# Attention of a hybrid block: earlier turning, split signals for keys and scores, and another place for one narrow sum

**Profile.** One profiled execution on the slowest core, in us unless ns is written; L12 is line 12 of the kernel. 1 busy time (PEld: TensorE's weight loads), 2 busy tenths in 40 slices (PEclk: granted clock), 3 DMA queues, 4 the chain that ended last, 5 costly groups with the idle time before them and its releaser, 6 DMA issues.

```text
span 1535.4 us, 27205 instructions
## 1 busy us (share of the span) xinstructions
PE 1396.1 (91%) x10501; PEld 953.1 (62%) x10541; DVE 1105.6 (72%) x3074; ACT 692.0 (45%) x1295; POOL 398.3 (26%) x586
## 2 busy tenths in 40 slices
PE   3499999999899998999988999999989999889998
PEld 2266667566665666666665666666666666666665
DVE  2766876768666696667966687777876779666785
ACT  3134554345434454336534365434543455433652
POOL 2031430224211251203502044021421125120340
PEclk9699999999999999999999999999999999999999
DMA  7000000000000000000000000000000000000000
GB/s 209 8 1 1 2 8 8 1 1 2 8 8 0 1 2 8 8 1 1 2 7 8 1 1 1 15 1 1 1 8 8 1 1 1 8 8 1 1 1 8
DMA packets 21425, 13.97 MB, mean 9 GB/s; under 512 B 8080, under 2 KB 20160, under 8 KB 21296
## 3 DMA queue, kind: packets, MB, share of 16 engines
q1 hardware_dynamic: 17136, 7.30, 1.9%
q10 hardware_dynamic: 3664, 3.55, 0.8%
q0 software_dynamic: 496, 1.37, 0.3%
HBM read 10.11 MB, written 2.10 MB: 8 GB/s over the span
## 4 chain that ended last, share of the span: by engine, by line
PE 78%; DVE 13%; ACT 3%; issue 2%; DMA 0%; POOL 0%; SPq 0%; DVEq 0%; POOLq 0%
PE PS L769 10%; PE PS L580 9%; PE PS L848 7%; PE PS L582 7%; PE PS L581 7%; PE PS L843 6%; PE PS L899 4%; PE PS L542 3%; PE PS L878 3%; PE PS L760 2%; PE PS L888 2%; PE PS L634 2%; PE PS L827 2%; PE PS L607 2%; PE PS L835 1%
## 5 line engine op out<-in xcount | busy, mean ns | idle before, releaser
L769 PE MATMUL PS<-wdT,region 128*128 128x128 f32 x1152 | 163.7, 286 | 12.0 <-DVE region L1447 9.0
L769 PEld LDWEIGHTS PS<-wdT,region 128*128 128x128 f32 x1152 | 138.7, 191 | 48.6 <-DVE region L1447 20.6
L1042 ACT ACTIVATE region<-PS 128x512 f32<-128x512 f32 x144 | 86.1, 598 | 140.0 <-PE PS L582 139.8
L848 PEld LDWEIGHTS PS<-Wst,region 128*64 128x64 f32 x1792 | 95.5, 136 | 84.9 <-issue 42.5
L1447 DVE TENSOR_TENSOR region<-region,PS 128x512 f32<-128x512 f32 x128 | 87.9, 687 | 63.2 <-PE PS L760 63.2
L848 PE MATMUL PS<-Wst,region 128*64 128x128 f32 x1792 | 122.6, 279 | 0.0
L1078 ACT ACTIVATE region<-PS 128x512 f32<-128x512 f32 x128 | 76.4, 597 | 100.5 <-PE PS L848 100.4
L1439 DVE TENSOR_TENSOR region<-region,PS 128x512 f32<-128x512 f32 x144 | 97.9, 680 | 28.3 <-ACT region L1042 27.0
L1610 POOL TENSOR_TENSOR region<-region,s 128x512 f32<-128x512 f32 x64 | 66.7, 1043 | 197.2 <-DVE s L1514 197.2
L1476 DVE TENSOR_REDUCE var<-region 128x8 f32<-128x512 f32 x128 | 86.9, 679 | 42.0 <-ACT region L1078 42.0
L843 PE MATMUL PS<-Est,sum 128*128 128x512 f32 x224 | 115.0, 595 | 0.0
(11 more groups left out here) (309 smaller groups left out, 3353.1 us busy)
## 6 DMA issues: line engine op xcount, KB each, us to landing
x<-L_attn_a_x SPq DMA_DIRECT2D x16, 128.0 KB, 2.8
out<-region SPq DMA_DIRECT2D x16, 128.0 KB, 2.5
region<-L_attn_b_wq ACTq DMA_DIRECT2D x1, 512.0 KB, 5.1
region<-L_ffn_Wg SPq DMA_DIRECT2D x1, 512.0 KB, 5.7
region<-L_ffn_Wu SPq DMA_DIRECT2D x1, 512.0 KB, 14.8
region<-L_attn_b_wk ACTq DMA_DIRECT2D x1, 512.0 KB, 7.7
region<-L_ffn_Wd SPq DMA_DIRECT2D x1, 512.0 KB, 21.5
region<-L_attn_b_wv ACTq DMA_DIRECT2D x1, 512.0 KB, 10.4
```

The source lines that it names most:

```text
L769: last = pe.matmul(PS[:, 0, c * P:(c + 1) * P], hid[k][:, c * P:(c + 1) * P], wdT[:, order[k], :], start=(k == 0 and c == 0), stop=(k == B ...
L848: last = pe.matmul(o[b * CHUNK:(b + 1) * CHUNK, h * P:(h + 1) * P], xT[:, hp, a:a + CHUNK], Wst[:, b, hp, :], start=False, stop=True, skip ...
L1042: act.activation(sg[k % 3], PS[:, 2 + k % 2, :], ACT.Silu).then_inc(S["sg_ready"], 1)
```

**Timings so far.**

| | us |
|---|---|
| median of 3 runs | 1529.56 |
| lowest, highest | 1524.48, 1535.84 |
| the profiled execution | 1537.28 |
| its span in the profile | 1535.4 |
| TensorE (PE) busy | 1396.1 (91%) |
| VectorE (DVE) busy | 1105.6 (72%) |
| ScalarE (ACT) busy | 692.0 (45%) |
| GpSimd (POOL) busy | 398.3 (26%) |
| mean granted clock of TensorE | 0.972 |

**Computes.**

```python
def _L0_attn_a_ref(x, Wqk, bqk, Wgate, bgate, Wproj, bproj):
    ...
    windows = jnp.array([max(4, BLOCK_SIZE // 2 ** h) for h in range(H)], dtype=jnp.int32)
    qk = x @ Wqk + bqk
    q, k = jnp.split(qk, 2, axis=-1)
    v = k
    ...
    mask = (j <= i)[None] & (j > i - windows[:, None, None])
    att = jnp.einsum('bhtd,bhsd->bhts', q, k) * (1.0 / math.sqrt(D))
    att = jnp.where(mask[None], att, -jnp.inf)
    att = jax.nn.softmax(att, axis=-1)
    out = jnp.einsum('bhts,bhsd->bhtd', att, v)
    combined = out.transpose(0, 2, 1, 3)
    gates = jax.nn.softmax(x @ Wgate + bgate, axis=-1)
    gated = (combined * gates[..., None]).reshape(Bx, Tx, C)
    return gated @ Wproj + bproj
```

**Patch.** The keys of the first batch are signalled twice, after four heads and after five. The scores are signalled in two parts for each batch, and the maxima begin with the first part. The fourth narrow sum stands ahead of the second maxima. The turning of the second batch's wide result stands ahead of the wait for the narrow sums, with three filler matmuls behind it in place of two, and the wait for the first `heads_ready` is dropped.

```diff
@@ PER_PAIR
-        ... "kw_ready": 1, ...
+        ... "kw_ready": 2, ...
-        ... "s_ps": 2, ...
+        ... "s_ps": 4, ...
@@ by_token(k)
                     if k == 1:
-                        pe.wait_ge(S["kw_ready"], at("kw_ready", 1))
+                        pe.wait_ge(S["kw_ready"], at("kw_ready", 2))
@@ scores(b)
                     part(PS[:, 0, :], lower, q0, kk[:, 0:4, 0:P])
-                    part(PS[:, 1, :], upper, q1, kk[:, 0:2, :])
+                    part(PS[:, 1, :], upper, q1, kk[:, 0:2, :]).then_inc(S["s_ps"], 1)
+                    if b == 0:
+                        pe.wait_ge(S["kw_ready"], at("kw_ready", 2))
                     part(PS[:, 3, 0:P], lower, q0, kk[:, 4, 0:P])
                     part(PS[:, 2, :], upper, q1, kk[:, 2:4, :])
                     part(PS[:, 3, P:3 * P], lower, q1, kk[:, 4, :]).then_inc(S["s_ps"], 1)
@@ attention, TensorE
                 weighted(1)
                 keep_clock(4, 2)
+                turned(1)
+                keep_clock(0, 3)
                 pe.wait_ge(S["narrow_out"], at("narrow_out", 2))
-                turned(1)
-                pe.wait_ge(S["heads_ready"], at("heads_ready", 1))
-                keep_clock(0, 2)
                 pe.wait_ge(S["heads_ready"], at("heads_ready", 2))
                 for k in range(2):
                     out_transposed(k, 0)
@@ attention, VectorE
-                last.then_inc(S["kw_ready"], 1)
+                    if h >= 3:
+                        last.then_inc(S["kw_ready"], 1)
 
                 def maxima(b):
-                    dve.wait_ge(S["s_ps"], at("s_ps", b + 1))
+                    dve.wait_ge(S["s_ps"], at("s_ps", 2 * b + 1))
                     m = rowmax[:, b, :, WIDE * HD:WIDE * HD + WIDE]
                     dve.reduce_max(m[:, 0, 0:4], PS[:, 0, :].rearrange("p (h n) -> p h n", n=P), AX.X)
                     dve.reduce_max(m[:, 1, 0:2], PS[:, 1, :].rearrange("p (h n) -> p h n", n=TOKENS), AX.X)
+                    dve.wait_ge(S["s_ps"], at("s_ps", 2 * b + 2))
                     dve.reduce_max(m[:, 1, 2:4], PS[:, 2, :].rearrange("p (h n) -> p h n", n=TOKENS), AX.X)
...
                 gate_maxima()
+                scored = mark(narrow_scores(3))
                 maxima(1)
-                scored = mark(narrow_scores(3))
                 narrow_maxima(scored)
                 max_row(1)
```

More of the change, by code:

```diff
@@ L495, in hybrid_block @@
         "xb_ready": 3, "xn_ready": 16, "xnT_ps": 4, "xnT_ready": 4, "xnT_parts": 3, "ln_var": 5, "ln_std": 5,
-        "kw_ps": 2, "qw_ps": 1, "qw_ready": 1, "kw_ready": 1, "kw2_ready": 1, "tok_ps": 4, "tok_ready": 4, "v_ready": 2,
+        "kw_ps": 2, "qw_ps": 1, "qw_ready": 1, "kw_ready": 2, "kw2_ready": 1, "tok_ps": 4, "tok_ready": 4, "v_ready": 2,
         "gate_arg": 1, "gate_exp": 1, "gate_ready": 1, "qk_ready": 4, "narrow_arg": 1, "narrow_exp": 1, "narrow_ready": 1,
-        "weights_ready": 2, "narrow_out": 2, "s_ps": 2, "max_ready": 2, "maxT_ps": 2, "maxT_ready": 2, "sT_ps": 4, "probT_ready": 4, "pv_ps": 2, "wideT_ready": 4, "turned": 2,
+        "weights_ready": 2, "narrow_out": 2, "s_ps": 4, "max_ready": 2, "maxT_ps": 2, "maxT_ready": 2, "sT_ps": 4, "probT_ready": 4, "pv_ps": 2, "wideT_ready": 4, "turned": 2,
         "heads_ready": 2, "outT_ps": 2, "outT_ready": 2, "proj_ps": 2, "x_new": 4,
```

**Predicted.** The prediction took the chain of waits through TensorE and VectorE in attention as the bound. Order 2.1 us plus clock 1.1 us a pair made 3.2 us, times eight 26 us, so 1504 us, range 1491 to 1517.

**Effect.** The edit saved 1.0% of the run time.

| | before, us | after, us |
|---|---|---|
| median of 6 runs | 1527.03 | 1513.49 |
| lowest, highest | 1523.40, 1535.84 | 1512.60, 1517.45 |
| span of the profiled execution | 1535.4 | 1513.7 |
| mean granted clock of TensorE | 0.972 | 0.982 |

The ratio is 0.9896 with a 95% interval of 0.986 to 0.9932: about 1% faster (the two medians alone give 0.9911), inside the forecast range of 1491 to 1517 us and above its centre of 1504 us. The two spans differ by 21.7 us, more than the medians with 13.5 us, because the profiled execution of before took 1537.28 us, longer than each of its six runs in the table. So lengths inside a pair are read from the traces, and totals from the runs.

The account below looks back on a forecast made before the run.

Parts of the forecast that it names:

- The order of the work: Attention: three shortened waits between TensorE and VectorE, together about 2.1 us a pair, 17 us over eight pairs.
- The first scores: Attention: the first score product needs four VectorE key copies, not five, and starts about 0.46 us earlier.
- The fourth narrow sum: Attention: 0.44 us sum fills VectorE's idle 0.57 us before the second maxima; narrow chain some 0.5 us earlier.
- The turning ahead of the wait: End of attention: turned while VectorE sums, its 1.08 us wait and a filler vanish; transposes near 283.7 instead of 285.43.
- the second step: Attention: VectorE's idle 0.57 us takes the fourth narrow sum; TensorE's wait for the lowered queries shrinks by some 0.35 us.
- the third: End of attention: turning while VectorE sums; with the narrow chain 0.5 us earlier, transposes start 1.7 us earlier.
- The clock: Attention after the shorter idle stretch: full clock gives about 2.2 us more; half expected, 1.1 us a pair.
- gap of 1.30 us: Precedent from elsewhere, followed by clock 0.53, though later; grounds for expecting half the clock gain after about 1.4 us idle.
- a clock that holds: Case for the whole kernel: 1495 us if TensorE's clock holds.
- one that falls as before: Case for the whole kernel: 1512 us if TensorE's clock falls as before.
- The way to slower: Attention: fourth narrow sum waits for GpSimd, delays second maxima 0.5 us, clock falls; about 1534 us. Slower by over 1%: 0.03.

**Why the prediction was right in direction and too large in size.**

**The cause.** The kernel became faster, from 1527.03 to 1513.49 us, because TensorE and VectorE wait less for each other in the attention of each of the eight pairs of batches. With fillers (matmuls whose result nobody reads) added that keep TensorE's granted clock at 1.00 in both kernels, the kernel before took 1519.17 us and the changed one 1503.45 us: 15.7 us, and the attention of one pair 35.14 and 33.15 us, 1.99 us times eight. What the clock does beside this costs both kernels about the same. Holding it gains 10.0 us on the changed kernel (1513.49 to 1503.45 us), and on the kernel before 7.9 us from the median above or 10.9 us from the 1530.05 us of its twenty later runs.

**The order of the work: 17 us forecast, 15.7 us measured.** The forecast read three waits from the timeline.
- The first scores waited for the last of five key copies, and were to start 0.46 us earlier. They start 0.45 us earlier (2.04 instead of 2.49 us after the first copy). That the earlier first maxima would add nothing also held: the token products on TensorE still end later.
- The fourth narrow sum was to fill VectorE's idle 0.57 us and to bring the narrow chain about 0.5 us forward. With the split signals and the earlier sum alone the transposes of the finished heads start 1.20 us earlier, of which 0.45 us is the keys, so this was about 0.75 us. Of that the sum, which leaves the stretch behind the maxima, is 0.44 us; the maxima themselves start about 0.2 us earlier as well (14.72 us into the pair instead of 15.35 us, of which 0.45 us is the keys).
- The turning ahead of the wait was to remove VectorE's second wait and a filler, 1.2 us. Alone it brought the transposes forward by 0.77 us (28.41 to 27.64 us) against the pairs whose fillers ran at the full clock, and by 1.1 us against those where they ran at half of it (28.71 to 28.78 us). The forecast had taken its start from one of the latter, and there from 285.43 us, the modelled end of a filler, while the transposes start at 285.26 us.

So the second step was too small and the third too large, and their sum came closer than either.

**The clock: 9 us forecast, between 2 us lost and 1 us won measured. This is the term that was mis-sized.** Of the 13.5 us between the medians the order has 15.7 us, so the clock took 2.2 us back; against the 1530.05 us of the later runs it added 0.8 us. The forecast expected the idle stretch to shrink from 2.12 to about 1.4 us, and the clock to hold in half of the pairs. The stretch is 1.30 us, and in the profiled execution the clock held through the attention in four pairs of eight. The half was luck: it was read from a "gap of 1.30 us" that was only a window, laid inside an idle stretch of 1.88 us at the end of layer C:

```profile
217.40 0.33 PE L565 MATMUL PS<-ident,xn 128*128 128x128 f32 x1 [1.88 <-DVE xn L1202]
```

The forecast also set 2.2 us on each such pair, read from one pair before, and took all eight pairs before to be like it. In the profiled execution of the kernel before the attention took 37.2 to 37.4 us in pairs 1 to 4 and 35.9 us in pairs 5 to 8. The clock fell in all eight, as the projection's 1.93 to 2.08 us shows against 1.16 us where it holds, but later in pairs 5 to 8 (the turning took 0.63 us in the second pair and 0.44 us in the fifth). From the start of the transposes to the first gate matmul of layer B, pairs 2 to 4 before took about 8.5 us and pairs 5 to 8 7.5 us; after the change it is 6.7 us where the clock holds and 8.1 us where it falls. So from there on a pair gains 1.8 or 0.8 us where the clock holds, and against the better pairs before it loses 0.6 us where it falls.

The forecast also looked at the clock in the attention alone. Layer C has an idle stretch of 1.88 us near its end, with the same instructions around it, in all the traces without added fillers. Before, the clock held behind it in pairs 5 to 8 (layer C 87.66 to 87.68 us), while with the turning moved alone it fell there in all eight pairs (89.19 to 89.63 us). That kernel's attention ran at the full clock in seven pairs (34.33 to 34.35 us), and from the second pair on a whole pair still took 180.8 to 181.3 us, against 180.85 to 180.89 us in pairs 5 to 7 before. A clock kept up in one place was lost in the other, and the median fell by only 3.6 us (1530.05 to 1526.42 us). Neither part of the change alone does much better than the fastest of the twenty runs of the kernel before (1524.55 us): the fastest run with the turning moved alone took 1524.10 us, with the split signals and the earlier sum alone 1524.01 us, and with the whole change 1512.60 us.

The forecast named 1495 us for a clock that holds and 1512 us for one that falls as before, counted from 1529.56 us, the median of three runs. With the clock held by fillers, in layer C too, the changed kernel took 1503.45 us, and without them 1513.49 us, close to the second figure although the clock held in half of the pairs. That the time lies inside the forecast range is thus owed to the order of the work and to the width of the range, and not to the reasoning on the clock.

The Trainium skill, on the page "TensorE: Matmul & The Clock Gate", section "Part 1: The HAM clock gate", says that the monitor's activity window runs freely and does not start anew with a kernel. The traces agree with that: the same idle stretch near the end of layer C is followed by a clock of 0.50 in the second pair of the kernel with the turning moved alone, and of 1.00 in the fifth pair of the kernel before. They do not show that this is the reason.

**The way to slower that the forecast named**, the fourth narrow sum held up by GpSimd's products and holding up the second maxima by 0.5 us, did not come about: in the second pair the sum starts at 267.69 us, right behind the gate maxima and without a wait.

**What stays open.** Why the clock falls in just these pairs was not settled by a run of its own. The traces show that an earlier or later pair meets the fall elsewhere; what sets the pattern in a given execution was not tried. Twenty runs of the kernel before spread over 11 us and six of the changed one over 5 us; with the clock held, five and four runs spread over 2.2 and 0.6 us. This fits a pattern of falls that differs from run to run; only one run of each kernel was traced. The keys and the narrow sum were not tried apart from each other: their shares are read from the traces.

**What to carry to other kernels.**

Read a wait's worth from where the next engine in the chain then waits, and add the waits up; done from the rows, that sum was 17 us for a measured 15.7 us here, with two of its three terms off in opposite directions. Before a gap is used as a precedent, read its whole length from the timeline: a window laid inside it shows only a part. Work out what the clock gives back over all repetitions of a stage, not from one, and over every idle stretch of the loop, since a fall avoided in one stage may come in another. To tell an order from the clock, fill the idle stretches of both kernels with matmuls nobody reads, and compare those.

**What the runs showed of the hardware.**

The granted clock behind an idle stretch is not set by its length alone. The 1.88 us in layer C were followed by 1.00 in the fifth pair of the kernel before, and by 0.50 in the second pair of the kernel with the turning moved alone. The 1.30 us in the attention after the change were followed by 0.52 in the second pair and 1.00 in the fourth.

In the changed kernel thirteen more fillers a pair, in the two idle stretches, brought 10.0 us (1513.49 to 1503.45 us) and took the spread from 4.85 us (six runs, 1512.60 to 1517.45) to 0.60 us (four runs, 1503.09 to 1503.69).
